# Output stage of a mixture-of-experts kernel: rows of six experts of four batches turned and split during the last expert, turns four batches ahead, last two batches finished by VectorE

## The chip, the cores and the metric

The kernel runs on one core of a Trainium2 chip. The metric is the device time of one launch in microseconds (us). The core has a matrix engine (TensorE, PE in the rows; PEld is its weight load), VectorE (DVE), ScalarE (ACT), GpSimd (POOL) and SyncE (SP), which only issues transfers. The engines run their own instruction streams and meet at semaphores. Matmuls write PSUM, which has eight banks of 512 f32 for each partition; POOL's additions here work in SBUF alone.

## The reference, cut to what matters

`x` has 16 batches (NB) of 128 tokens with 256 features (D). A gated cross-attention comes first and is not touched. Then comes a layer with eight experts (NE) in which each expert picks its 33 best tokens (CAP) of each batch:

```python
scores = softmax(einsum('bsd,ed->bse', x, router_w))
gate_vals, sel_idx = top_k(swapaxes(scores, 1, 2), capacity)
tokens = x[b_idx, sel_idx]
h = gelu(einsum('becd,edh->bech', tokens, w1) + b1)
y = einsum('bech,ehd->becd', h, w2) + b2
out = zeros_like(x).at[b_idx, sel_idx].add(y * gate_vals[..., None])
x = x + tanh(g_ffn[0]) * out
```

The output stage is the last two lines: every expert row is multiplied by its gate, added to its token's row, scaled by `tanh(g_ffn)` and added to `x`.

## The kernel before, in words

The layer's tokens are kept turned: `xsel` holds, for each half `k` of the features (KD = 2 halves of 128), each batch and each of the 264 slots (SLOTS, 8 experts x 33), one column. The order of work is written out by hand for each engine; each block of code below is one engine's instruction stream, and `rounds` (line 85) unrolls the first round of a stage, puts the middle ones into a loop and unrolls the last `tail` ones. f32 accuracy is had by splitting an operand into a rounded high part (f32r) and a low rest, so most products come in three matmuls (`product`, line 1348).

**Expert stage** (`stage_f` of each engine, eight times). PE makes the hidden layer (`hidden`, line 1634) in eight groups into banks 0 to 3, then six small products for the gates (`turn_gates`), then `y`: for `k` = 0 into banks 4 and 5 and for `k` = 1 into banks 6 and 7, eight groups (`m`) of six matmuls each (lines 1661 to 1672). ACT applies the gelu (line 922) and makes the high part of the next weights; DVE splits `h` (lines 1307, 1308), and moves `y` plus its bias back into `xsel` after each `k` (line 1324, semaphore `y_ready`). In the last expert DVE also compares the ranks (line 1300, eight instructions), which gives the selection matrix `hot_t` for the scatter.

**Output stage** (`stage_g`), batch by batch. The 264 slots are cut into three chunks (CHUNKS): experts 0 to 2 and 3 to 5 with 99 rows each, experts 6 and 7 with 66 rows.

1. PE turns a batch back to rows by six transposes (`turn_rows`, line 1678; line 1691): chunks 0 and 1 share a bank, chunk 2 has the next one. Even batches have banks 0 and 1, odd ones 2 and 3, so the turns of a batch wait for the low rows of the batch two earlier.
2. ACT multiplies each chunk by its gate and rounds it to the high row (`high_rows`, line 947, three instructions).
3. DVE subtracts that from the gated row, which gives the low row (`low_rows`, line 1335, three instructions).
4. PE adds the rows to the tokens: six matmuls with `hot_t` (line 1707), high and low part of each chunk, into bank 6 or 7.
5. ACT scales the sum by `tanh(g_ffn)` into `outb` (`scale_out`, line 954), POOL adds `x` (line 670), SP sends the batch to memory (line 535).

What sets the order around the change: on PE the turns stand two batches ahead of the scatter, the batch b + 2 in front of the scatter of b; on ACT the three high rows of b + 2 stand in front of `scale_out` of b:

```python
        high_rows(0, 0)
        high_rows(0, 1)
        def stage_g(i):
            for u in range(4):
                high_rows(*shift(i, u, 2))
                scale_out(i, u)
```

The first turn of all waits for `y_ready` of the last expert: chunk 2 holds experts 6 and 7, so it needs both its halves, but chunks 0 and 1 are of experts that were finished earlier. ACT waits for the last `y_ready` before its first high row. The high and low rows lie where `h` lay in SBUF, and can't be written before `y` is done.

Of the kernel before, what the change touches and what calls it, by code (L numbers as in the profile page):

```python
# [22 lines left out]
P = 128  # L23
# [4 lines left out]
NE = 8  # L28
# [100 lines left out]
def build(nc, x, ctx, g_x, g_f, Wq, bq, Wk, bk, Wv, bv, Wo, bo, router, w1, b1, w2, b2, out):  # L129
# [73 lines left out]
    def b2_col(e, k):  # L203
# [37 lines left out]
    xsel = f("xsel", [P, KD, NB, SLOTS], F32)  # L241
    w1_hi = f("w1_hi", [P, KD, HID], F32R)
    w1_lo = f("w1_lo", [P, KD, HID], F32R)
    w2_hi = f("w2_hi", [P, MH, D], F32R)
# [6 lines left out]
    h_lo = f("h_lo", [P, MH, 2, HALF], F32R)  # L251
    xs_hi = f("xs_hi", [P, KD, ETOK], F32R)
# [32 lines left out]
    yrow_hi = [g_(f"yrow_hi{u}", [P, 3, D], F32R) for u in range(4)]  # L285
    yrow_lo = [g_(f"yrow_lo{u}", [P, 3, D], F32R) for u in range(4)]
    outb = [g_(f"outb{u}", [P, D], F32) for u in range(4)]
    assert g_.at <= f_end, (g_.at, f_end)
# [48 lines left out]
    hotb_ready, parts_ready, yt_done, hot_turned = (sem(n) for n in ("hotb_ready", "turn_ready", "yt_done", "hot_turned"))  # L337
    yhi_ready, ylo_ready, gate_cut_done, gate_ready, hott_ready = (
        sem(n) for n in ("yhi_ready", "ylo_ready", "gate_cut_done", "gate_ready", "hott_ready"))
# [57 lines left out]
    def w1_piece(t, n):  # L397

        return t[:, :, HID // W1_PIECES * n:HID // W1_PIECES * (n + 1)]

# [11 lines left out]
    def _(sp):  # L412
# [129 lines left out]
    def _(pool):  # L542
# [130 lines left out]
        rounds(pool, NB // 4, stage_g)  # L673

    @block.scalar
    def _(act):
# [258 lines left out]
        act.wait_ge(y_ready, KD * NE)  # L935

        def high_rows(i, u):

            b = 4 * i + u
            if within(b, NB):  # L940
                act.wait_ge(gate_ready, b + 1)
                need(act, scat_done, b - 3)
                for j, (e0, e1) in enumerate(CHUNKS):
                    rows = (e1 - e0) * CAP
                    if j != 1:
                        act.wait_ge(yt_done, 2 * b + j // 2 + 1)
                    act.activation(yrow_hi[u][0:rows, j, :], ps[0:rows, 2 * (u % 2) + j // 2, j % 2 * D:j % 2 * D + D], ACT.Copy,  # L947
                                   scale=gate[0:rows, bass.ds(b, 1), j]).then_inc(yhi_ready, 1)

        def scale_out(i, u):  # L950
            b = 4 * i + u
            act.wait_ge(scat_done, b + 1)
# [14 lines left out]
    def _(dve):  # L967
# [329 lines left out]

        def compare_ranks(batches):
# [4 lines left out]
        def stage_f(e):  # L1303
# [18 lines left out]
            for k in range(KD):  # L1322
                dve.wait_ge(y_done, KD * e + k + 1)
# [6 lines left out]
        def low_rows(i, u, j):  # L1330
            b = 4 * i + u
            rows = (CHUNKS[j][1] - CHUNKS[j][0]) * CAP
            dve.wait_ge(yhi_ready, 3 * b + max(j, 1) + 1)

            dve.scalar_tensor_tensor(yrow_lo[u][0:rows, j, :], ps[0:rows, 2 * (u % 2) + j // 2, j % 2 * D:j % 2 * D + D],
                                     gate[0:rows, bass.ds(b, 1), j], f32(yrow_hi[u][0:rows, j, :]),
                                     ALU.mult, ALU.subtract).then_inc(ylo_ready, 1)

        def stage_g(i):
            for u in range(4):  # L1340
                for j in range(3):
# [396 lines left out]
```

## Time and profile before

| | us |
|---|---|
| time, median of 3 runs (413.05 to 414.25) | 413.09 |
| time of the profiled execution | 413.13 |
| its span in the profile | 411.4 |
| PE busy | 376.3 (91%) |
| DVE busy | 303.2 (74%) |
| ACT busy | 259.7 (63%) |
| POOL busy | 183.3 (45%) |

The profile is of one execution. The span is what its records cover; the execution's own time is 1.7 us longer than that. Busy time is the sum over an engine's instructions, and the shares are averages over the whole kernel: the attention, the eight experts and the output stage have different limits, so they can't tell what bounds the output stage. Times in the rows are microseconds from the span's start, unless a column says ns. A matmul row's duration covers its way through the array, so rows that stand one behind the other overlap; the distance from start to start tells the pace.

### The profile page before, as it was taken

The numbers are of one execution on the slowest core, as the hardware profiler recorded it, in microseconds if no ns is written. First come the engines' busy times: TensorE is split into PE (matmuls) and PEld (weight loads), VectorE is DVE, ScalarE is ACT, GpSimd is POOL, SyncE is SP. The second block draws the span as 40 slices with busy tenths as digits, with TensorE's granted clock in tenths as the row PEclk, the third lists the DMA queues.
The fourth block names the chain that finished last, engine by engine and source line by source line (L and its number), as shares of the span: only waits on it lengthen the run. The fifth ranks groups of instructions, "written<-read, shape, count | busy, mean of one in ns | idle before, by whom it ended". The sixth has DMA issues, their size and how long they took to land.

```text
span 411.4 us, 11000 instructions
## 1 busy us (share of the span) xinstructions
PE 376.3 (91%) x3754; PEld 358.3 (87%) x3755; DVE 303.2 (74%) x688; ACT 259.7 (63%) x479; POOL 183.3 (45%) x166
## 2 busy tenths in 40 slices
PE   2899986899999998779999999999999999999895
PEld 1789975888988987459899999999999999999795
DVE  6699987889889888687937658393856739297684
ACT  4389977988888889988515345361535436150795
POOL 3256676877877777658350402205050310500244
PEclk9999997999999999779999999999999999999998
DMA  7547999567858571003068431405033230300022
GB/s 231 169 138 215 276 263 269 159 164 184 212 166 190 162 250 36 32 6 104 0 173 203 144 104 61 143 0 197 7 102 102 91 113 2 100 1 0 25 91 90
DMA packets 44082, 51.18 MB, mean 124 GB/s; under 512 B 3638, under 2 KB 37908, under 8 KB 44052
## 3 DMA queue, kind: packets, MB, share of 16 engines
q1 hardware_dynamic: 42420, 49.22, 41.0%
q10 hardware_dynamic: 1632, 1.57, 1.3%
q8 instruction: 17, 0.28, 0.3%
q14 instruction: 13, 0.11, 0.1%
HBM read 36.95 MB, written 8.45 MB: 110 GB/s over the span
## 4 chain that ended last, share of the span: by engine, by line
PE 67%; DVE 16%; ACT 7%; issue 6%; DMA 1%; POOL 1%; DVEq 1%; ACTq 0%; SPq 0%; POOLq 0%
PE ps L1352 17%; PE ps L1356 17%; PE ps L1354 17%; DVE mneg L1040 5%; PE ps L1422 3%; PE ps L1614 2%; PE ps L1691 2%; PE ps L1707 2%; PE ps L1460 1%; PE ps L1461 1%; ACT yrow_hi L947 1%; PE ps L1523 1%; ACT p L784 1%; DMA wraw<-in_L_xattn_Wk_dram 1%; DVE xn L1004 1%
## 5 line engine op out<-in xcount | busy, mean ns | idle before, releaser
L637 POOL TENSOR_TENSOR w_lo<-w1raw,w_hi 128x2048 fp32r<-128x2048 f32 x7 | 36.4, 5201 | 119.4 <-ACT w_hi L865 119.4
L612 POOL TENSOR_TENSOR p_lo<-p,p_hi 128x512 f16<-128x512 f32 x64 | 74.4, 1169 | 21.4 <-ACT p_hi L792 21.1
L922 ACT ACTIVATE h<-ps,const_t 128x528 f32<-128x528 f32 x64 | 44.8, 700 | 39.6 <-PE ps L1356 35.4
L1352 PE MATMUL ps<-xs_hi,w_hi 128*128 128x264 f32 x256 | 52.7, 284 | 1.2 <-ACT h L922 1.0
L1352 PE MATMUL ps<-h_hi,w_hi 128*128 128x264 f32 x256 | 52.8, 288 | 0.0
L1354 PE MATMUL ps<-xs_lo,w_hi 128*128 128x264 f32 x256 | 52.5, 284 | 0.0
L1356 PE MATMUL ps<-xs_hi,w_lo 128*128 128x264 f32 x256 | 52.5, 283 | 0.0
L870 ACT ACTIVATE w_hi<-w2raw 128x2048 fp32r<-128x2048 f32 x8 | 15.4, 1919 | 58.8 <-PE ps L1356 58.8
L1356 PE MATMUL ps<-h_hi,w_lo 128*128 128x264 f32 x256 | 52.1, 285 | 0.0
L1354 PE MATMUL ps<-h_lo,w_hi 128*128 128x264 f32 x256 | 52.1, 285 | 0.0
L1324 DVE TENSOR_SCALAR xsel<-ps,const_t 128x528 f32 (+1 forms) x16 | 12.3, 767 | 52.2 <-PE ps L1356 52.2
L1308 DVE TENSOR_TENSOR h_lo<-h,h_hi 128x528 fp32r<-128x528 f32 x64 | 46.3, 723 | 2.2
L1040 DVE TENSOR_REDUCE mneg<-ps 128x4 f32<-128x512 f32 x64 | 43.2, 682 | 5.3 <-PE ps L1422 4.5
L784 ACT ACTIVATE p<-ps 128x512 f32<-128x512 f32 x64 | 37.7, 590 | 6.5 <-PE ps L1461 6.4
L1352 PEld LDWEIGHTS ps<-xs_hi,w_hi 128*128 128x128 f32 x256 | 39.6, 188 | 2.2 <-issue 1.9
L792 ACT ACTIVATE p_hi<-p 128x512 f16<-128x512 f32 x64 | 40.3, 629 | 1.1
L1356 PEld LDWEIGHTS ps<-xs_hi,w_lo 128*128 128x128 f32 x256 | 40.0, 189 | 0.0
L1352 PEld LDWEIGHTS ps<-h_hi,w_hi 128*128 128x128 f32 x256 | 39.7, 189 | 0.0
L1354 PEld LDWEIGHTS ps<-xs_lo,w_hi 128*128 128x128 f32 x256 | 39.7, 188 | 0.0
L1354 PEld LDWEIGHTS ps<-h_lo,w_hi 128*128 128x128 f32 x256 | 39.7, 188 | 0.0
L1356 PEld LDWEIGHTS ps<-h_hi,w_lo 128*128 128x128 f32 x256 | 39.6, 188 | 0.0
L1307 DVE CAST h_hi<-h 128x528 fp32r<-128x528 f32 x64 | 28.8, 450 | 14.2 <-ACT h L922 13.4
(201 smaller groups left out, 1034.9 us busy)
## 6 DMA issues: line engine op xcount, KB each, us to landing
w1raw<-in_L_ffn_w_dram SPq DMA_DIRECT2D x8, 1024.0 KB, 4.8
w2raw<-in_L_ffn_w_dram SPq DMA_DIRECT2D x8, 1024.0 KB, 5.3
vring<-vparts SPq DMA_DIRECT2D x8, 400.0 KB, 3.6
qk_scratch<-qparts SPq DMA_DIRECT2D x16, 192.0 KB, 2.7
qk_scratch<-kparts SPq DMA_DIRECT2D x16, 192.0 KB, 2.5
qst<-qk_scratch SPq DMA_DIRECT2D x16, 192.0 KB, 3.1
kst<-qk_scratch SPq DMA_DIRECT2D x16, 192.0 KB, 3.6
hot_t<-rank_rows SPq DMA_DIRECT2D x8, 264.0 KB
```

Of the source, the lines that this page charges most:

```text
L612: pool.tensor_tensor(p_lo[r][:, heads, :], p32[:, g], p_hi[r][:, heads, :], ALU.subtract).then_inc(plo_ready, 1)
L637: pool.tensor_tensor(w1_lo[:], w1raw[:], f32(w1_hi[:]), ALU.subtract).then_inc(w1lo_ready, W1_PIECES)
L784: act.activation(p32[:, g].rearrange("p h t -> p (h t)"), ps[:, g % 2, :], ACT.Exp, scale=float(DK) ** -0.5).then_inc(exp_done, 1)
L792: act.activation(p_hi[r][:, GH * g:GH * g + GH, :], p32[:, g], ACT.Copy).then_inc(phi_ready, 1)
L870: act.activation(w2_hi[:], w2raw[:], ACT.Copy).then_inc(w2hi_ready, 1)
L922: act.activation(h32[m % 2][:], ps[:, 2 * (m % 2):2 * (m % 2) + 2, 0:HALF], ACT.Gelu, bias=b1_col(e, m)).then_inc(gelu_done, 1)
L1040: dve.tensor_reduce(mneg[u % 2][:, GH * g:GH * g + GH], ps[:, 5 + g % 2, :].rearrange("p (h t) -> p h t", h=GH), AX, ALU.max, negate=True) ...
L1307: step.then_wait(dve.tensor_copy(h_hi[:, m], h32[m % 2][:]))
L1308: dve.tensor_tensor(h_lo[:, m], h32[m % 2][:], f32(h_hi[:, m]), ALU.subtract).then_inc(hlo_ready, 1)
L1352: pe.matmul(outs[j], hi, rhs_hi[j], start=first, stop=False)
L1354: pe.matmul(outs[j], hi, rhs_lo[j], start=False, stop=False)
L1356: ins = pe.matmul(outs[j], lo, rhs_hi[j], start=False, stop=last)
```

## The change

Chunks 0 and 1 of a batch are now called its wide rows, chunk 2 its rest.

- **During the last expert.** PE turns the wide rows of batches 0 and 1 in front of the first group of `y` for `k` = 1, and those of batches 2 and 3 in front of its sixth group: sixteen transposes into banks 0 and 2. ACT makes their eight high rows once the last hidden group is done, DVE their eight low rows between its two moves of `y`. PE's last expert is unrolled for that.
- **After it.** PE scatters the wide rows of batches 0 and 1, waits for `y_ready`, and turns the rest of batches 0 to 3. From then on the turns are four batches ahead (AHEAD), behind the scatter of b and not in front of it; ACT has `scale_out` of b in front of the high rows of b + 4.
- **Last two batches** (BY_DVE): DVE takes the scatter's sum from PSUM, scales it and adds `x` in one instruction (`whole_out`), in place of one of ACT and one of POOL. SP sends them on a semaphore of their own.
- **Places.** The high rows and one buffer of low rows lie over `w1_hi` and `w1_lo`, the other low rows over `xs_hi` and `xs_lo`; the scatter goes into banks 4 and 5; the rest of batches 2 and 3 goes into banks 6 and 7 (`row_place`).

The diff, without the moved addresses, the semaphores and the lines that only drop the functions described above (`low_row` is to DVE what `high_row` is to ACT, with the instruction of line 1335; `turn_row` is one transpose of line 1691 into the bank of `row_place`; `scatter` issues the matmuls of line 1707 for the chunks it is given, into bank 4 or 5; POOL's and SP's loops leave out or rename the last two batches):

```diff
+    AHEAD = 4
+    BY_DVE = 2
+
+    def row_place(b, u, j):
+
+        bank = 2 * (u % 2) + j // 2
+        if is_known(b) and b in (2, 3) and j == 2:
+            bank = 6 + b % 2
+        return bank, j % 2 * D
...
+        def high_row(b, u, j, ready):
+            rows = (CHUNKS[j][1] - CHUNKS[j][0]) * CAP
+            bank, at = row_place(b, u, j)
+            act.activation(yrow_hi[u][0:rows, j, :], ps[0:rows, bank, at:at + D], ACT.Copy,
+                           scale=gate[0:rows, bass.ds(b, 1), j]).then_inc(ready, 1)
+
+        def high_wide(i, u):
+            b = 4 * i + u
+            if within(b, NB):
+                need(act, scat_done, b - AHEAD + 1)
+                act.wait_ge(wide_turned, b + 1)
+                high_row(b, u, 0, wide_hi)
+                high_row(b, u, 1, wide_hi)
+
+        def high_rest(i, u):
+            b = 4 * i + u
+            if within(b, NB):
+                act.wait_ge(rest_turned, b + 1)
+                high_row(b, u, 2, rest_hi)
 
         def scale_out(i, u):
             b = 4 * i + u
+            if is_known(b) and b >= NB - BY_DVE:
+                return
             act.wait_ge(scat_done, b + 1)
             need(act, out_landed[u], 16 * i)
-            act.activation(outb[u][:], ps[:, 6 + u % 2, 0:D], ACT.Copy, scale=tg[:, 1:2]).then_inc(scaled_ready, 1)
-
-        high_rows(0, 0)
-        high_rows(0, 1)
+            act.activation(outb[u][:], ps[:, 4 + u % 2, 0:D], ACT.Copy, scale=tg[:, 1:2]).then_inc(scaled_ready, 1)
+
+        act.wait_ge(h_done, MH * NE)
+        act.wait_ge(gate_ready, NB)
+        for u in range(AHEAD):
+            high_wide(0, u)
+        for u in range(AHEAD):
+            high_rest(0, u)
 
         def stage_g(i):
             for u in range(4):
-                high_rows(*shift(i, u, 2))
                 scale_out(i, u)
+                high_wide(*shift(i, u, AHEAD))
+                high_rest(*shift(i, u, AHEAD))
 
...
             for k in range(KD):
+                if k == 1 and is_known(e) and e == NE - 1:
+                    for u in range(AHEAD):
+                        low_wide(0, u)
                 dve.wait_ge(y_done, KD * e + k + 1)
...
+        for u in range(AHEAD):
+            low_rest(0, u)
+
+        def whole_out(i, u):
+
+            b = 4 * i + u
+            dve.wait_ge(scat_done, b + 1)
+            dve.wait_ge(x2_copied[u], 16 * (NB // 4 + 1))
+            dve.wait_ge(out_landed[u], 16 * i)
+            dve.scalar_tensor_tensor(outb[u][:], ps[:, 4 + u % 2, 0:D], tg[:, 1:2], x2_all[:, b, :], ALU.mult, ALU.add).then_inc(last_ready, 1)
 
         def stage_g(i):
             for u in range(4):
-                for j in range(3):
-                    low_rows(i, u, j)
-
-        rounds(dve, NB // 4, stage_g)
+                low_wide(*shift(i, u, AHEAD))
+                low_rest(*shift(i, u, AHEAD))
+                if is_known(i) and 4 * i + u >= NB - BY_DVE:
+                    whole_out(i, u)
+
+        rounds(dve, NB // 4, stage_g, tail=1)
...
+        def turn_wide(b):
+
+            need(pe, wide_lo, 2 * (b - 1))
+            for j in range(2):
+                for k in range(KD):
+                    ins = turn_row(b, j, k)
+            ins.then_inc(wide_turned, 1)
+
+        def turn_rest(b):
+            if b >= AHEAD:
+                pe.wait_ge(rest_lo, b - 1)
+            for k in range(KD):
+                ins = turn_row(b, 2, k)
+            ins.then_inc(rest_turned, 1)
...
+                    if k == 1 and m in (0, 5) and is_known(e) and e == NE - 1:
+
+                        pe.wait_ge(gelu_done, MH * NE)
+                        for b in (0, 1) if m == 0 else (2, 3):
+                            turn_wide(b)
...
+        def scatter_wide(b):
+            pe.wait_ge(wide_lo, 2 * b + 2)
+            need(pe, scaled_ready, b - 1)
+            scatter(b, (0, 1), False)
+
+        def scatter_rest(b):
+            pe.wait_ge(rest_lo, b + 1)
+            scatter(b, (2,), True)
...
-        turn_rows(0)
-        turn_rows(1)
+        pe.wait_ge(y_ready, KD * NE - 1)
+        scatter_wide(0)
+        scatter_wide(1)
+        pe.wait_ge(y_ready, KD * NE)
+        for b in range(AHEAD):
+            turn_rest(b)
+            if b >= 2:
+                scatter_wide(b)
+            scatter_rest(b)
+            if b + AHEAD < NB:
+                turn_wide(b + AHEAD)
+                turn_rest(b + AHEAD)
```

PE at the end of the last expert. Names: `h_hi` and `h_lo` are the hidden layer, `w_hi` and `w_lo` the second weights, `ident` the unit matrix of a transpose. Before, the last `y` product is followed by the branch of the expert loop and the turns of batch 0:

```order
L1352 MATMUL ps<-h_hi,w_hi 128x264 x2
L1354 MATMUL ps<-h_lo,w_hi 128x264 x2
L1356 MATMUL ps<-h_hi,w_lo 128x264 x2
L89 REGISTER_ALU
L89 COMPARE_AND_BRANCH
L1691 MATMUL ps<-ident,xsel 99x128 [waits y_ready,hott_ready]
L1691 MATMUL ps<-ident,xsel 99x128
L1691 MATMUL ps<-ident,xsel 66x128
L1691 MATMUL ps<-ident,xsel 99x128 [waits y_ready]
```

Changed, at the same place the last product is followed by eight scatter matmuls of batches 0 and 1 (`yrow_hi_188` and `yrow_lo_192` are batch 0's rows, 189 and 193 batch 1's) and only then by turns, of 66 rows each:

```order
L1421 MATMUL ps<-h_hi,w_lo 128x264 x2
L1773 MATMUL ps<-yrow_hi_188,hot_t 128x256 [waits wide_lo,y_ready,hott_ready]
L1773 MATMUL ps<-yrow_lo_192,hot_t 128x256
L1773 MATMUL ps<-yrow_hi_188,hot_t 128x256
L1773 MATMUL ps<-yrow_lo_192,hot_t 128x256
L1773 MATMUL ps<-yrow_hi_189,hot_t 128x256 [waits wide_lo]
L1773 MATMUL ps<-yrow_lo_193,hot_t 128x256
L1773 MATMUL ps<-yrow_hi_189,hot_t 128x256
L1773 MATMUL ps<-yrow_lo_193,hot_t 128x256
L1689 MATMUL ps<-ident,xsel 66x128 [waits y_ready]
L1689 MATMUL ps<-ident,xsel 66x128 x7
L1773 MATMUL ps<-yrow_hi_188,hot_t 128x256 [waits rest_lo]
```

The sixteen wide transposes stand further ahead, inside `y` for `k` = 1; the first eight of them between its groups for `k` = 0 and `k` = 1:

```order
L1419 MATMUL ps<-h_lo,w_hi 128x264 x2
L1421 MATMUL ps<-h_hi,w_lo 128x264 x2
L1689 MATMUL ps<-ident,xsel 99x128 [waits gelu_done,y_ready,gate_cut_done]
L1689 MATMUL ps<-ident,xsel 99x128 x7
L1417 MATMUL ps<-h_hi,w_hi 128x264 x2
```

What moved on PE: sixteen transposes from behind the wait for `y_ready` to in front of it, and eight scatter matmuls into that wait.

ACT behind its last gelu (`h`). Before, all high rows (`yrow_hi`) and scaled sums (`outb`) wait for `y_ready`:

```order
L922 ACTIVATE h_136<-ps,const_t 128x528 [waits hlo_ready,h_done]
L947 ACTIVATE yrow_hi_184<-ps,gate 99x256 [waits yt_done,gate_ready,y_ready]
L947 ACTIVATE yrow_hi_184<-ps,gate 99x256
L947 ACTIVATE yrow_hi_184<-ps,gate 66x256 [waits yt_done]
L947 ACTIVATE yrow_hi_185<-ps,gate 99x256 [waits yt_done,gate_ready]
L947 ACTIVATE yrow_hi_185<-ps,gate 99x256
L947 ACTIVATE yrow_hi_185<-ps,gate 66x256 [waits yt_done]
L947 ACTIVATE yrow_hi_186<-ps,gate 99x256 [waits yt_done,gate_ready]
L947 ACTIVATE yrow_hi_186<-ps,gate 99x256
L947 ACTIVATE yrow_hi_186<-ps,gate 66x256 [waits yt_done]
L954 ACTIVATE outb_192<-ps,tg 128x256 [waits scat_done]
```

Changed, the wide rows of batches 0 to 3 (188 to 191; those of 188 stand just ahead of this piece) wait only for their turns, then come the four rests, and the first scaled sum:

```order
L964 ACTIVATE yrow_hi_189<-ps,gate 99x256 [waits wide_turned]
L964 ACTIVATE yrow_hi_189<-ps,gate 99x256
L964 ACTIVATE yrow_hi_190<-ps,gate 99x256 [waits wide_turned]
L964 ACTIVATE yrow_hi_190<-ps,gate 99x256
L964 ACTIVATE yrow_hi_191<-ps,gate 99x256 [waits wide_turned]
L964 ACTIVATE yrow_hi_191<-ps,gate 99x256
L964 ACTIVATE yrow_hi_188<-ps,gate 66x256 [waits rest_turned]
L964 ACTIVATE yrow_hi_189<-ps,gate 66x256 [waits rest_turned]
L964 ACTIVATE yrow_hi_190<-ps,gate 66x256 [waits rest_turned]
L964 ACTIVATE yrow_hi_191<-ps,gate 66x256 [waits rest_turned]
L987 ACTIVATE outb_184<-ps,tg 128x256 [waits scat_done]
L964 ACTIVATE yrow_hi_188<-ps,gate 99x256 [waits wide_turned,scat_done]
```

What moved on ACT: eight of the rows that stood behind `y_ready` stand in front of it, and the scaled sum stands in front of the high rows of the batch four later.

## Rows read from the trace of the kernel before

**Rows 1.** Stretches in the last expert and the output stage: busy us (instructions), granted clock (PEclk).
```profile
core 0: us, PE busy (x) PEld busy (x) DVE busy (x) ACT busy (x) POOL busy (x), PEclk, DMA share, GB/s
...
369.40:381.70 12.30, 12.30 (x107) 12.28 (x104) 8.09 (x19) 0.70 (x1) 0.00 (x0) 1.00 0.00 0
...
386.00:390.00 4.00, 4.00 (x37) 4.00 (x37) 3.39 (x9) 4.00 (x13) 1.47 (x2) 1.00 0.09 33
390.00:400.00 10.00, 10.00 (x85) 9.75 (x85) 8.76 (x21) 10.00 (x30) 5.10 (x7) 1.00 0.26 93
```

**Rows 2.** Chain that ended last, around the end of the last expert: start us, us, what.
```profile
381.38 0.26 PE ps L1356 x2
...
381.66 0.78 DVE xsel L1324
...
382.48 0.58 PE ps L1691 x3
383.06 0.84 ACT yrow_hi L947 x2
...
386.48 0.66 PE ps L1691 x6
387.13 0.71 PE ps L1707 x6
```

**Rows 3.** ACT's timeline in the output stage: start us, us, instructions.
```profile
383.06 2.27 ACT L947 ACTIVATE yrow_hi<-ps,gate 99x256 fp32r<-99x256 f32 x6 [12.77 <-PE ps L1691]
385.64 1.19 ACT L947 ACTIVATE yrow_hi<-ps,gate 99x256 fp32r<-99x256 f32 x3 [0.31 <-PE ps L1691]
386.72 0.47 ACT L954 ACTIVATE outb<-ps,tg 128x256 f32<-128x256 f32 x1
...
405.30 0.67 ACT L954 ACTIVATE outb<-ps,tg 128x256 f32<-128x256 f32 x1
...
407.71 0.47 ACT L954 ACTIVATE outb<-ps,tg 128x256 f32<-128x256 f32 x1 [0.97 <-PE ps L1707]
```

**Rows 4.** All high rows of line 947: duration ns min/median/max, first and last start.
```profile
L947 ACT ACTIVATE yrow_hi<-ps,gate x48: 464/540/663, 383.1 to 404.9; 99x256 fp32r<-99x256 f32 x32, 66x256 fp32r<-66x256 f32 x16
```

**Rows 5.** PE's timeline: `y` of the last expert, then the output stage.
```profile
369.65 0.49 PE L1352 MATMUL ps<-h_hi,w_hi 128*128 128x264 f32 x2
...
386.31 0.82 PE L1691 MATMUL ps<-ident,xsel 128*99 128x128 f32 x6
386.89 0.36 PE L1707 MATMUL ps<-yrow_hi,hot_t 99*128 99x256 f32 x1
...
389.06 0.82 PE L1691 MATMUL ps<-ident,xsel 128*99 128x128 f32 x6
...
405.25 0.38 PE L1707 MATMUL ps<-yrow_hi,hot_t 99*128 99x256 f32 x1 [0.22 <-DVE yrow_lo L1335]
...
406.70 0.39 PE L1707 MATMUL ps<-yrow_hi,hot_t 99*128 99x256 f32 x1 [0.47 <-DVE yrow_lo L1335]
```

**Rows 6.** DVE's timeline from the compared ranks to the last low rows.
```profile
372.58 4.31 DVE L1300 TENSOR_SCALAR hot_t<-hot_t,slot_of 99x1024 fp32r<-99x1024 f32 x8
376.81 0.75 DVE L1324 TENSOR_SCALAR xsel<-ps,const_t 128x528 f32<-128x528 f32 x1
...
383.93 3.84 DVE L1335 SCALAR_TENSOR_TENSOR yrow_lo<-ps,gate,yrow_hi 99x256 fp32r<-99x256 f32 x9 [1.51 <-ACT yrow_hi L947]
...
405.38 1.27 DVE L1335 SCALAR_TENSOR_TENSOR yrow_lo<-ps,gate,yrow_hi 99x256 fp32r<-99x256 f32 x3 [0.18 <-ACT yrow_hi L947]
```

**Rows 7.** All low rows of line 1335: duration ns min/median/max, first and last start.
```profile
L1335 DVE SCALAR_TENSOR_TENSOR yrow_lo<-ps,gate,yrow_hi x48: 469/474/486, 383.9 to 406.2; 99x256 fp32r<-99x256 f32 x32, 66x256 fp32r<-66x256 f32 x16
```

**Rows 8.** POOL's timeline, last additions.
```profile
406.14 1.51 POOL L670 TENSOR_TENSOR outb<-outb,x_all 128x256 f32<-128x256 f32 x2 [0.72 <-ACT outb L954]
408.36 0.72 POOL L670 TENSOR_TENSOR outb<-outb,x_all 128x256 f32<-128x256 f32 x1 [0.71 <-ACT outb L954]
```

More of the change, by code:

```diff
@@ L284, in build @@
     g_ = Map(h_at)
-    yrow_hi = [g_(f"yrow_hi{u}", [P, 3, D], F32R) for u in range(4)]
-    yrow_lo = [g_(f"yrow_lo{u}", [P, 3, D], F32R) for u in range(4)]
     outb = [g_(f"outb{u}", [P, D], F32) for u in range(4)]
-    assert g_.at <= f_end, (g_.at, f_end)
+    assert g_.at <= xs_at
+    over_w1, over_xs = Map(w1_at), Map(xs_at)
+    yrow_hi = [over_w1(f"yrow_hi{u}", [P, 3, D], F32R) for u in range(4)]
+    yrow_lo = [(over_w1 if u == 0 else over_xs)(f"yrow_lo{u}", [P, 3, D], F32R) for u in range(4)]
+    assert over_w1.at <= w1_end and over_xs.at <= f_end
     ps = es.enter_context(nc.psum_tensor("ps", [P, 8, 512], F32))
@@ L1296, in sum_gates, with low_row, low_wide, low_rest @@
             dve.tensor_reduce(gate[0:CROWS, bass.ds(b, 1), :].rearrange("p o j -> p (o j)"), gate_cut[0:CROWS, c], AX, ALU.add).then_inc(gate_ready, 1)
+        def low_row(b, u, j, ready):
+            rows = (CHUNKS[j][1] - CHUNKS[j][0]) * CAP
+            bank, at = row_place(b, u, j)
+            dve.scalar_tensor_tensor(yrow_lo[u][0:rows, j, :], ps[0:rows, bank, at:at + D],
+                                     gate[0:rows, bass.ds(b, 1), j], f32(yrow_hi[u][0:rows, j, :]),
+                                     ALU.mult, ALU.subtract).then_inc(ready, 1)
+        def low_wide(i, u):
+            b = 4 * i + u
+            if within(b, NB):
+                dve.wait_ge(wide_hi, 2 * b + 2)
+                low_row(b, u, 0, wide_lo)
+                low_row(b, u, 1, wide_lo)
+        def low_rest(i, u):
+            b = 4 * i + u
+            if within(b, NB):
+                dve.wait_ge(rest_hi, b + 1)
+                low_row(b, u, 2, rest_lo)
         def compare_ranks(batches):
@@ L1696, in _ @@
-        pe.wait_ge(hott_ready, 8)
-        turn_rows(0)
-        turn_rows(1)
-        for b in range(NB):
-            c = b % 2
-            turn_rows(b + 2)
-            pe.wait_ge(ylo_ready, 3 * b + 3)
-            need(pe, scaled_ready, b - 1)
-            for j, (e0, e1) in enumerate(CHUNKS):
-                rows = (e1 - e0) * CAP
-                for part in (yrow_hi, yrow_lo):
-                    ins = pe.matmul(ps[:, 6 + c, 0:D], hot_t[0:rows, b, j, :], part[b % 4][0:rows, j, :],
-                                    start=(j == 0 and part is yrow_hi), stop=(j == 2 and part is yrow_lo))
-            ins.then_inc(scat_done, 1)
+        rounds(pe, NE, stage_f, tail=1)
@@ new lines, in scatter @@
+        def scatter(b, chunks, last):
+            c = b % 2
+            for j in chunks:
+                rows = (CHUNKS[j][1] - CHUNKS[j][0]) * CAP
+                for part in (yrow_hi, yrow_lo):
+                    ins = pe.matmul(ps[:, 4 + c, 0:D], hot_t[0:rows, b, j, :], part[b % 4][0:rows, j, :],
+                                    start=(j == 0 and part is yrow_hi), stop=(j == 2 and part is yrow_lo))
+            if last:
+                ins.then_inc(scat_done, 1)
+        def scatter_wide(b):
+            pe.wait_ge(wide_lo, 2 * b + 2)
+            need(pe, scaled_ready, b - 1)
+            scatter(b, (0, 1), False)
```

60 lines of the change are left out of this document (20 added, 40 removed).

## Prediction

> **What bounds the kernel now.** First the stretches [rows 1]. In the last expert PE is busy all 12.30 us and ACT 0.70, so PE bounds it and ACT is nearly free. From 386 us on ACT is busy without a gap (4.00 of 4.00, then 10.00 of 10.00), and PE reads busy too; DVE has room. The granted clock is 1.00, the upper level (2.4 GHz), in all three, so no stretch is cold. Two engines that read full can't both be the bound, so I look at starts. PE's turns of successive batches start at 386.31 and, two batches on, at 389.06 [rows 5]: 1.375 us a batch while nothing holds it. ACT's scaled sums start at 386.72 and, thirteen batches on, at 405.30 [rows 3]: 1.43 a batch, four instructions, **0.357 us each**, with no idle time printed; and its durations creep from 0.47 to 0.67, as they do when work queues. So ACT sets the pace, PE could go 4% faster, and 16 batches of four ACT rows are what the stage costs.
>
> The chain shows the entry [rows 2]: last `y` product until 381.63, DVE's move of `y` 0.78, three transposes 0.58, first high row at 383.06. That is 1.43 us in which ACT does nothing. ACT also has a hold behind its sixth row: 383.06 + 6 x 0.357 = 385.20, but the seventh starts at 385.64 [rows 3], 0.44 late. The last high row starts at 404.9 [rows 4]; from there to the end of the span, 411.4, is 6.5: DVE, six matmuls (from 406.70) [rows 5], the scaled sum at 407.71 [rows 3], POOL's addition 408.36 to 409.08 [rows 8], then 2.3 for the transfer and the end.
>
> **The change, part by part.** The sum is made against the profiled execution (413.13, span 411.4), which stands 0.04 from the median of 413.09. About 0.3%, 1.24 us, is what a measurement of this kernel can tell from no change.
>
> *Sixteen transposes move in front of the end of `y`.* They stand on the bounding engine, so they count in full. Six transposes take 0.655 in the chain (0.66 at 386.48) [rows 2], 0.109 each: 16 x 0.109 = **+1.75**. From below: 386.31 to 386.89 [rows 5] is 0.58 for six, 0.097 each, 1.55. From above: three from rest take 0.58 [rows 2], 0.19 each, 3.1. I take 0.109, since PE is warm and running here. `y` then ends at 383.38.
> The Trainium skill ("TensorE: Matmul & The Clock Gate", Back-to-back issue gap) gives a stream of weight load and matmul of 128 columns about 81 ns each. By that estimate the sixteen would cost 1.3 and the time would be 0.45 us lower; the rows of this kernel are 0.097 to 0.109, and the rows are taken.
>
> *Do these turns wait?* `y` of the last expert runs from 369.65 to 381.63 [rows 2, 5] in 16 groups of 0.74, so `k` = 0 ends near 375.7. The first eight turns need no buffer. The next eight come five groups later, near 380.3, and wait for the low rows of batches 0 and 1. Those stand on DVE behind the compared ranks (372.58, 4.31 long) and the first move of `y` (376.81, 0.75) [rows 6]; four low rows at 0.40 (three span 1.27, one lasts 0.474) [rows 6, 7] end at 379.3. One microsecond to spare: cost nothing; if that is used up, each microsecond of lateness costs one.
>
> *DVE's second move of `y` is queued behind eight low rows.* The last four wait for ACT's four high rows, which start about 0.15 after the last turn (381.1), end by 382.4, and DVE is through near 383.4, as `y` ends. A late 0.1 us hides, because PE first scatters the wide rows of batches 0 and 1 (eight matmuls, 0.95 where six take 0.71 [rows 2]): until 384.35, while the move (0.78) ends at 384.2. Then two turns, some 0.45 until their result is there (three took 0.58): first rest on ACT at 384.8. From the end of `y` to ACT's first row: 1.42, before 1.43. **0.0**.
>
> *ACT's rows behind that.* Before, 48 high rows and 13 sums up to the last high row: 60 spacings x 0.357 = 21.4 plus the hold 0.44, and indeed 404.9 - 383.06 = 21.85. After, 8 of the 48 are done early, and one sum fewer stands in front (12): 40 + 12 rows, 51 x 0.357 = 18.2. New hold: the first sum waits for the rest row (0.47), the low row (0.47), two matmuls (0.5) and three handovers, about 1.6 against four rows, 1.43; and the next high row for its turn, 0.1: 0.25 together. 18.45 against 21.85: **-3.4**. The last high row starts at 403.25.
>
> *Does the pace of 1.43 hold?* PE turns b + 4 once DVE has the low rows of b + 2, then scatters b + 1, for which ACT's next sum waits. From the start of the high rows of b + 2: high 0.95, low 0.92, turns 0.66, scatter 0.72 and 0.26 until it is through, 3.5; ACT reaches that sum eleven rows later, 3.93. 0.4 to spare, so ACT stays the bound, at PE's 1.375 a batch or DVE's 1.2.
>
> *The tail.* Let T be the last high row's start. The scatter of batch 14 needs bank 4, which the sum of batch 12 frees: start T + 0.36, 0.67 long [rows 3], T + 1.05. Twelve matmuls, 2 x 0.72 and 0.26: T + 2.75. DVE's last instruction, priced as a low row (0.47, same width, one input in PSUM): T + 3.25, in place of ACT's and POOL's, which took 407.71 to 409.08, 1.4. POOL's last addition (batch 13) ends near T + 2.65, ahead of it. With the same 2.3 behind it: T + 5.6, before T + 6.5: **-0.9**. The four last transfers now start within 1.4 us, before in 4.3; if they crowd each other, up to +0.5.
>
> Sum: 1.75 + 0.0 - 3.4 - 0.9 = -2.55: span 408.85, **time 410.6 us**.
>
> **The rivals.**
> *PE becomes the bound (no change).* If PE stops twice a batch for low rows and restarts cost 0.1 each (three transposes from rest, 0.58, exceed three in a stream, 0.33, by 0.25 [rows 2]; a running weight load hides part of it), a batch costs 1.575, 0.145 more than 1.43; over 12 batches +1.75: 412.35. For it: four ordered waits per batch on PE. Against: before has as many, and ran at 1.375.
> *The ring binds (slower).* The ring of 3.5 has PE's turns in front of a scatter that ACT waits for, where before the sum waited behind the high rows. Beyond 3.93, the batch lengthens by about 1/2.75 of the excess. ACT's queue (0.67 for 0.47) and two restarts would bring it to 3.9. The gain is gone at a batch of 1.64, a ring of 4.5; at 4.8, time 414.4. Nothing in the rows supplies that microsecond.
> *The early rows don't run early.* If ACT's eight rows only start behind `y`, 8 x 0.357 = 2.85 come back: 413.45, no change. The order lets them go; only a late DVE could hold them.
> *More than forecast.* Turns at 0.097, no hold, quicker tail: 409.9.
>
> **How the numbers follow.** The forecast, with the better case, has 0.85; PE as bound 0.09; early rows late 0.02; ring 0.04. The range: down 0.2 for the turns, 0.25 for the holds, 0.4 for the tail, 409.7; up 1.3 for turns as from rest or the transfers and a part of the PE case, 411.8. Faster by over 0.3% (below 411.85) 0.85, within 0.11, slower 0.04.
>
> **What would show it.** Right: `y` ends 1.6 to 2.0 later in the span; ACT's eight rows and DVE's eight lie in front of that, without a hold of PE inside `y`; ACT then has no gap and a pace of 1.43 from about 386.5; DVE ends the chain, not POOL. Wrong: a pace above 1.5 with ACT idle before its sums (ring, or PE), a wait of PE in front of the second eight turns, DVE's second move starting late, or last transfers that take over 2.3.

## The result

The changed kernel takes 410.30 us (median of 5, 409.86 to 411.25), the kernel before 413.09 beside it: a ratio of 0.9935, 95% interval 0.9914 to 0.9956. The forecast was 410.6, between 409.7 and 411.8. The profiled execution of the changed kernel took 411.09 us with a span of 409.2, so it is one of the slower ones of its five, and part of that lies ahead of the change: VectorE's compared ranks start at 372.92 in it, at 372.58 before [rows 6]. From there to the end of the span it is 36.3 us, before 38.8. The **2.5 us** between them are what the change does in these two traces; the sum of the prediction was -2.55.

The chain of waits of the changed kernel (start us, us, what), from the end of `y` for `k` = 0 to the last instruction:

```profile
376.08 0.87 PE ps L1689 x8
...
380.62 0.87 PE ps L1689 x8
...
383.44 0.24 PE ps L1421 x2
383.68 0.95 PE ps L1773 x8
384.63 0.34 PE ps L1689 x2
...
384.99 0.48 ACT yrow_hi L964
...
386.56 0.46 ACT outb L987
...
403.51 0.13 ACT yrow_hi L964
...
403.86 0.65 ACT outb L987
...
404.65 1.69 PE ps L1773 x12
...
406.36 0.48 DVE outb L1400
```

The two groups of eight turns stand inside `y` with no wait ahead of them, 0.109 us a turn. Behind `y` (383.68) come the eight scatter matmuls that fill VectorE's move, two turns, and ScalarE's first row at 384.99. The last high row starts at 403.51, and VectorE ends the chain, where POOL did before [rows 8].

ScalarE's timeline (start us, us, instructions, idle time ahead and what ended it), to be held against [rows 3]:

```profile
376.64 1.57 ACT L964 ACTIVATE yrow_hi<-ps,gate 99x256 fp32r<-99x256 f32 x4 [6.01 <-PE ps L1689]
381.09 1.57 ACT L964 ACTIVATE yrow_hi<-ps,gate 99x256 fp32r<-99x256 f32 x4 [2.88 <-PE ps L1689]
384.99 1.55 ACT L964 ACTIVATE yrow_hi<-ps,gate 66x256 fp32r<-66x256 f32 x4 [2.33 <-PE ps L1689]
386.56 0.47 ACT L987 ACTIVATE outb<-ps,tg 128x256 f32<-128x256 f32 x1
387.06 1.19 ACT L964 ACTIVATE yrow_hi<-ps,gate 99x256 fp32r<-99x256 f32 x3
```

Eight rows run in time that ScalarE had idle. Behind `y` there are two short holds: 384.99 + 4 x 0.357 is 386.42, and the first sum starts at 386.56; the next row could start at 386.92 and starts at 387.06. That is 0.28 together, where 0.25 was forecast.

VectorE's timeline, to be held against [rows 6]:

```profile
372.92 4.31 DVE L1358 TENSOR_SCALAR hot_t<-hot_t,slot_of 99x1024 fp32r<-99x1024 f32 x8
377.15 0.76 DVE L1385 TENSOR_SCALAR xsel<-ps,const_t 128x528 f32<-128x528 f32 x1
377.83 1.65 DVE L1339 SCALAR_TENSOR_TENSOR yrow_lo<-ps,gate,yrow_hi 99x256 fp32r<-99x256 f32 x4
381.97 1.66 DVE L1339 SCALAR_TENSOR_TENSOR yrow_lo<-ps,gate,yrow_hi 99x256 fp32r<-99x256 f32 x4 [2.49 <-ACT yrow_hi L964]
383.72 0.77 DVE L1385 TENSOR_SCALAR xsel<-ps,const_t 128x528 f32<-128x528 f32 x1
```

The first four low rows end at 379.48, 1.1 us ahead of the second eight turns. The second four end at 383.63, and the move of `y`, which stands behind them, starts 0.04 after the last product: VectorE was through 0.05 us before it was needed.

### The profile page after: what moved, and what is told of

It is laid out like the page before. It is cut to its first block, busy times and chain, and to the rows that moved or that the text cites. A ratio compares the mean times of both kernels' runs of the same rounds, so it can differ in the third digit from the quotient of the medians.

```text
span 409.2 us, 10917 instructions
## 1 busy us (share of the span) xinstructions
PE 376.3 (92%) x3755; PEld 358.7 (88%) x3755; DVE 305.2 (75%) x690; ACT 259.0 (63%) x477; POOL 182.0 (44%) x164
## 3 DMA queue, kind: packets, MB, share of 16 engines
q10 hardware_dynamic: 1632, 1.57, 1.3%
## 4 chain that ended last, share of the span: by engine, by line
PE 72%; DVE 13%; ACT 5%; issue 4%; DMA 2%; POOL 1%; SPq 0%; DVEq 0%; ACTq 0%
PE ps L1417 18%; PE ps L1419 18%; PE ps L1421 18%; DVE mneg L1078 5%; PE ps L1487 3%; PE ps L1689 2%; PE ps L1773 2%; PE ps L1679 2%; PE ps L1525 1%; PE ps L1526 1%; PE ps L1588 1%; DMA cin<-in_ctx_dram 1%; PE ps L1436 1%; ACT p L810 1%; DVE o L1156 1%
```

## The experiments

Single executions of one kernel differ by 1 to 3 us, and the point at which the output stage begins wanders with them, so two runs that differ by less than 0.8 us can't be told apart by their medians. The stage itself, from the end of `y` to the end of the span, repeats far better: 25.5 in all four kernels that turned out to leave it alone (the changed kernel, the fourth, sixth and ninth run). So each run is read by three things: its ratio to the kernel before, that stretch, and the distance from the start of one group of PE's turns to the next (its step; the table has the usual one from batch 8 on).

| run | median us | ratio, 95% interval | stretch us | PE's step us |
|---|---|---|---|---|
| before | 413.09 | 1 | 29.8 | 1.44 |
| changed | 410.30 | 0.9935 (0.9914 to 0.9956) | 25.5 | 1.44 |
| 1: ends by ScalarE and POOL | 410.99 | 0.9962 (0.9945 to 0.9979) | 26.2 | 1.44 |
| 2: turns behind `y` | 412.37 | 0.9985 (0.9973 to 0.9996) | 29.3 | 1.44 |
| 3: VectorE sums, ahead | 410.23 | 0.9946 (0.9928 to 0.9965) | 25.9 | 1.37, one in four 1.64 |
| 4: more PE | 410.89 | 0.9942 (0.9923 to 0.9962) | 25.5 | 1.47 |
| 5: VectorE sums, between | 411.10 | 0.9955 (0.9938 to 0.9971) | 25.5 | 1.37 to 1.56 |
| 6: less PE | 410.46 | 0.9929 (0.9903 to 0.9955) | 25.5 | 1.44 |
| 7: half the early rows | 411.05 | 0.9961 (0.9943 to 0.9980) | 26.7 | 1.44 |
| 8: less ScalarE | 409.98 | 0.9933 (0.9908 to 0.9957) | 24.6 | 1.37 |
| 9: four wide banks | 410.44 | 0.9943 (0.9920 to 0.9965) | 25.5 | 1.44 |
| 10: 9 and VectorE sums | 410.62 | 0.9932 (0.9909 to 0.9955) | 25.2 | 1.38, one in four 1.57 or 1.74 |
| 11: 10 and turns ahead | 410.34 | 0.9935 (0.9913 to 0.9958) | 25.9 | 1.38, one in four 1.56 or 1.74 |
| 12: three banks each, VectorE sums | 409.47 | 0.9908 (0.9885 to 0.9932) | 24.9 | 1.37 |

### What each part is worth: runs 1, 2 and 7

**Run 1** gives the last two batches back to ScalarE and POOL.

```diff
-    BY_DVE = 2
+    BY_DVE = 0
```

> The changed kernel with the sums of the last two batches left to ScalarE and GpSimd, as before. Theory (ScalarE sets the pace, the tail is a term of its own): up to the last high row nothing moves; behind it the last scatter is followed by ScalarE's sum (0.48), a handover (0.17) and GpSimd's addition (0.72) in place of VectorE's 0.48, so the time from the last high row to the end of the span goes from 5.7 to 6.5 to 6.6 us, and the kernel is 0.8 to 0.9 us slower than the changed one (about 411.1). Rival (the last four transfers crowd each other, so an earlier sum only waits for the transfer in front of it): 0 to 0.3 us slower.

Its chain ends so:

```profile
402.86 0.65 ACT outb L987
...
403.64 0.97 PE ps L1773 x6
...
404.64 0.48 ACT outb L987
...
405.19 0.72 POOL outb L696
```

From its last high row (402.50) to the end of the span it takes 6.3 us, in the changed kernel 5.7. So VectorE's two instructions are worth 0.6 of the tail's gain, somewhat under what was expected. Of the other 0.2 between this run and the kernel before (6.5) almost nothing lies in the order: POOL's last addition ends 4.1 us behind the last high row in this run (406.63) and 4.2 before (409.08) [rows 8]. The rest lies behind that addition, 2.2 us here and 2.3 before, and why is not shown.

**Run 2** puts the sixteen turns, and the rows that hang on them, behind `y`; all else stays.

```diff
...
-                    if k == 1 and m in (0, 5) and is_known(e) and e == NE - 1:
...
+        for b in range(AHEAD):
+            turn_wide(b)
         pe.wait_ge(y_ready, KD * NE)
         for b in range(AHEAD):
             turn_rest(b)
+        scatter_wide(0)
+        scatter_wide(1)
```

> The changed kernel with the sixteen turns of the wide rows of batches 0 to 3 behind the last y product instead of inside y, everything else four ahead as in the changed kernel. Theory (ScalarE sets the pace): y ends 1.74 us earlier (two times 0.87 in the trace), but eight more ScalarE rows of 0.357 us, 2.85 us, stand behind it, and ScalarE is held once or twice for the low rows of batches 0 and 1 (0.3 to 0.9 us): 1.1 to 2.0 us slower than the changed kernel, about 411.4 to 412.3. Rival (the matrix engine sets the pace of the output stage): it has the same instructions in another order, so 0 to 0.4 us.

The time is 2.0 us above the changed kernel's, and from the compared ranks (372.19) to the end of the span it takes 38.3 us, 2.0 more than 36.3. So the early rows carry four fifths of the gain, and the tail the rest. By itself the lead of four batches makes the entry a little longer: the last high row (404.8) starts 23.6 behind the end of `y`, before 23.3 [rows 2, 4]. The chain there:

```profile
383.60 0.69 PE ps L1688 x4
...
384.32 0.85 ACT yrow_hi L964 x2
...
385.19 2.06 DVE yrow_lo L1339 x5
...
387.30 0.52 PE ps L1767 x2
...
387.84 0.45 ACT outb L987
```

A turn waits for low rows, and the first sum waits behind five low rows of VectorE in a row.

**Run 7** takes half the dose: batches 0 and 1 early, 2 and 3 behind `y`.

```diff
...
-                    if k == 1 and m in (0, 5) and is_known(e) and e == NE - 1:
+                    if k == 1 and m == 0 and is_known(e) and e == NE - 1:
...
         for b in range(AHEAD):
+            if b > 1:
+                turn_wide(b)
             turn_rest(b)
```

> Half the dose: only batches 0 and 1 have their wide rows turned, split and waiting before the end of y; those of batches 2 and 3 come with their rests behind it. ScalarE theory: y ends 0.87 us earlier (8 turns x 0.109), and four more ScalarE rows stand behind it, 4 x 0.357 = 1.43, so +0.56 against the changed kernel, time about 410.9, with the stretch from the end of y to the end of the span at 26.9 (25.5 + 1.43). PE theory: PE's work is the same in both, so the stretch grows by the 0.87 alone and the time stays at 410.3.

The stretch grew by 1.2, not 1.43, and not by the 0.87 of the PE theory. The missing 0.2 is the hold of 0.28: with eight rows and not four in front of it, the first sum (386.26) comes just 8 x 0.357 after ScalarE's first row behind `y` (383.40), so it waits for nothing. From the compared ranks the kernel takes 36.6, 0.3 above the changed one; the second half of the dose is worth that little because it brings the hold with it.

### Which engine sets the pace: runs 6, 8, 4 and 9

In the prediction ScalarE sets the pace of 1.43 and PE could go at 1.375. Runs 6, 8 and 4 make one engine lighter or heavier and leave the others alone; run 9 gives PE more buffers.

**Run 6**, PE lighter by one matmul a batch:

```diff
...
+            scatter(b, (2,), True, (yrow_hi,) if 4 <= b < 12 else (yrow_hi, yrow_lo))
```

> The changed kernel, with the low part of the rest's product left out of the scatter of batches 4 to 11 (eight matmuls in all, 0.12 us each; that part of the sum is missing in the output). Theory A (ScalarE sets the pace): PE gains nothing; its batch stays 1.44, the 0.12 appears as a longer hold at its turns (six turns 0.77 from start to start, not 0.65), time within 0.3 us of 410.3. Theory B (PE sets the pace): the batch falls to ScalarE's 1.425 at least, ScalarE's instructions stop growing (0.47 to 0.50 us each, where the changed kernel's sums reach 0.65), and the eight batches give up to 0.15 in the pace and 0.15 more in the tail.

**Run 8**, ScalarE lighter by half a row a batch:

```diff
...
+                high_row(b, u, 2, rest_hi, D if is_known(b) and b < AHEAD else P)
```

> The changed kernel, with ScalarE's rest row cut to 128 of its 256 columns from batch 4 on (the other half of these high rows keeps what an earlier batch left there, so the split of those columns is not the batch's own). One ScalarE instruction in four gets shorter by about 0.1 us, and nothing is added anywhere. Theory A (ScalarE sets the pace): the batch falls from 1.44 to PE's 1.375, six turns take 0.58 from start to start, ScalarE's instructions stop growing (0.46 to 0.50 us); 11 steps x 0.068 = 0.75, and about 0.1 in the last rest row: time about 409.5, the stretch behind y 24.7. Theory B (PE sets the pace): the steps stay 1.44 with ScalarE idle before its sums, time 410.2 or above. Theory C (the ring): its chain has one instruction of 0.1 less over two batches, so the step falls by 0.05 at most.

PE's turns (timeline) in the changed kernel:

```profile
390.32 0.88 PE L1689 MATMUL ps<-ident,xsel 128*99 128x128 f32 x6
391.75 0.89 PE L1689 MATMUL ps<-ident,xsel 128*99 128x128 f32 x6
393.20 0.89 PE L1689 MATMUL ps<-ident,xsel 128*99 128x128 f32 x6
```

with PE lighter (run 6):

```profile
390.00 0.89 PE L1689 MATMUL ps<-ident,xsel 128*99 128x128 f32 x6
391.44 0.90 PE L1689 MATMUL ps<-ident,xsel 128*99 128x128 f32 x6
392.88 0.90 PE L1689 MATMUL ps<-ident,xsel 128*99 128x128 f32 x6
```

and with ScalarE lighter (run 8):

```profile
395.74 0.82 PE L1689 MATMUL ps<-ident,xsel 128*99 128x128 f32 x6
397.11 0.82 PE L1689 MATMUL ps<-ident,xsel 128*99 128x128 f32 x6
398.49 0.82 PE L1689 MATMUL ps<-ident,xsel 128*99 128x128 f32 x6
```

A lighter PE changes nothing: 1.44, and the time that it no longer needs is spent waiting ahead of its turns. A lighter ScalarE lets PE go at 1.37, its groups shorten from 0.89 to 0.82, and the stretch falls by 0.9, more than in any other run. So **ScalarE sets the pace, and PE is the next bound, at 1.37**; both were steps of the prediction. That gain was expected in the time as well (409.5): it came to 409.98 with a ratio like the changed kernel's, so at that size only the stretch shows it.

ScalarE's sums of the output stage (durations ns min/median/max, first and last start), of the changed kernel, of run 6 and of run 8:

```profile
L987 ACT ACTIVATE outb<-ps,tg x14: 467/560/645, 386.6 to 404.3; 128x256 f32<-128x256 f32 x14
```
```profile
L987 ACT ACTIVATE outb<-ps,tg x14: 473/559/647, 386.2 to 404.1; 128x256 f32<-128x256 f32 x14
```
```profile
L987 ACT ACTIVATE outb<-ps,tg x14: 464/469/526, 386.4 to 403.5; 128x256 f32<-128x256 f32 x14
```

Where ScalarE is the bound its durations grow to 0.65; where it is not their median stays at 0.47 and the longest is 0.53. That is also why its starts (1.425 apart) and PE's steps (1.44) differ: the starts run ahead of the work, by 0.018 a batch. The stretch from 390 to 400 us (busy us of PE, PEld, DVE, ACT, POOL) of the changed kernel and of run 8:

```profile
390.00:400.00 10.00, 10.00 (x85) 9.66 (x84) 8.63 (x22) 10.00 (x30) 5.10 (x7) 1.00 0.26 93
```
```profile
390.00:400.00 10.00, 10.00 (x89) 9.98 (x89) 9.16 (x23) 10.00 (x31) 5.45 (x8) 1.00 0.28 98
```

PE and ScalarE read 10.00 in both. The weight load tells them apart: 9.66 where PE is held, 9.98 where it is the bound. The Trainium skill ("Perfetto Trace Analysis", Identifying the Most-Contended Engine) takes the load's busy share, beside the arithmetic done, and not the matmuls' busy share to judge TensorE's headroom, and these two traces agree. For ScalarE it takes the plain share as a fair measure; here 10.00 stands in run 8 too, where ScalarE waits (from 394.66 on the row behind a sum starts 0.39 to 0.44 after it, in the changed kernel 0.36), because its instructions overlap by 0.11 (0.47 long, 0.357 apart) and cover the wait. Here the growing duration decided, not the share.

**Run 4**, PE heavier by one small matmul behind the scatter of batches 4 to 11:

```diff
...
             scatter_rest(b)
+            if 4 <= b < 12:
+                idle_products(1, 6, 24)
```

> The changed kernel with one small matmul of 24 columns more (unused result) on the matrix engine behind the scatter of each of batches 4 to 11; six such matmuls take 0.25 us in the expert stage, so 0.04 to 0.05 us each. Theory (ScalarE sets the pace, the matrix engine has 0.055 us to spare per batch): the start of the scaled sums stays 1.43 us apart over those batches, time within 0.1 us of the changed kernel. Rival (the matrix engine sets the pace): 1.47 to 1.48 us apart, 0.3 to 0.4 us slower.

PE's timeline there (weight loads are PEld):

```profile
392.90 0.28 PE L1774 MATMUL ps<-yrow_lo,hot_t 66*128 66x256 f32 x1
...
393.02 0.19 PE L1465 MATMUL ps<-head_row,ident_b 128*128 128x24 bf16 x1
393.02 0.65 PEld L1690 LDWEIGHTS ps<-ident,xsel 128*99 128x99 f32 x6
393.06 0.88 PE L1690 MATMUL ps<-ident,xsel 128*99 128x128 f32 x6
```

The step rose to 1.47, 0.10 above PE's free 1.375, although the added matmul stands only 0.04 ahead of the next. The turns' first load starts with it (393.02) and has a matmul of 24 columns to hide under, where it had one of 256; the group takes 0.88 as if held. That this load makes up the other 0.06 is argued from these rows, not tried by itself. So the dose was larger than meant, and PE set the pace. The stretch stayed 25.5 all the same, because ScalarE's queue took up the eight steps of 0.03: its sums, grown to 0.59, fall back to 0.47 at the end. On its own this run couldn't tell the theories apart.

**Run 9** gives the wide rows four banks, so their turns wait for the low rows of four batches earlier.

```diff
+        if is_known(b) and b < AHEAD:
+            return 2 * (u % 2) + j // 2 if j < 2 or b < 2 else 4 + b, j % 2 * D
+        return ((0, 2, 6, 7)[u] if j < 2 else (1, 3, 1, 3)[u]), j % 2 * D
...
```

> The changed kernel with four banks for the wide rows (0, 2, 6, 7) in place of two: a batch's wide turns wait for the low rows of the batch four earlier, not two earlier. Nothing is added or taken from any engine. Theory A (ScalarE's queue sets 1.44; PE's hold of 0.07 at its first turn is only where that shows): PE's hold moves elsewhere and the pace stays 1.44, the stretch from the end of y to the end of the span stays at 25.5, time 410.3 within 0.3. Theory C (the ring of turn, high row, low row and turn, two batches long, sets the pace): its hold goes, PE runs at 1.375, the stretch falls by 0.7 to 24.8, time 409.6.

No change: the step is 1.44, the stretch 25.5. PE's hold went from the first turn to the rest's turns, whose ring still had two banks, and ScalarE's sums grow to 0.69, not 0.65. So the wide ring isn't the bound. A run with both rings deeper and ScalarE left as it is was not made. What speaks against any ring is that ScalarE's durations grow, and run 3 below: both of its rings have the two banks of the changed kernel, ScalarE is lighter and VectorE heavier, and three of its steps in four are 1.37.

### Can ScalarE's load go to VectorE: runs 3, 5, 10, 11 and 12

VectorE has 1.2 us of work in a batch of 1.44. In these runs it takes ScalarE's and POOL's part of batches 3, 7 and 11 as it does for the last two (`whole_out`), which leaves ScalarE 15 instructions in four batches, 1.35 us a batch.

**Run 3**, each such sum ahead of the next batch's low rows:

```diff
...
+                if u == 3 or is_known(i) and 4 * i + u >= NB - BY_DVE:
+                    whole_out(i, u)
                 low_wide(*shift(i, u, AHEAD))
                 low_rest(*shift(i, u, AHEAD))
```

> The changed kernel with the sum of every fourth batch (3, 7, 11, and 14 and 15 as in the change) on VectorE in one instruction, so that ScalarE has 15 rows per four batches instead of 16. Theory (ScalarE sets the pace at 1.43 us a batch): ScalarE could go at 1.34, the matrix engine is the next limit at 1.375 to 1.39; the pace falls to about that and the kernel is 0.4 to 0.6 us faster than the changed one, about 409.8. Rival A (the matrix engine already sets 1.43): pace unchanged, 0.0. Rival B (VectorE, with 13 rows of 0.40 us and their waits per four batches, becomes the bound): pace 1.45 or more, 0.2 us or more slower.

The forecast missed: the stretch is 25.9, not shorter. Its timeline around the sum of batch 7:

```profile
396.20 0.86 PE L1693 MATMUL ps<-ident,xsel 128*99 128x128 f32 x6
396.42 0.47 DVE L1403 SCALAR_TENSOR_TENSOR outb<-ps,tg,x_all 128x256 f32<-128x256 f32 x1
...
397.04 0.36 PE L1777 MATMUL ps<-yrow_hi,hot_t 99*128 99x256 f32 x1
```

PE goes at 1.37 for three batches, and in the fourth its scatter starts 0.84 behind its turns, not 0.58, as it waits for the bank that VectorE's sum frees. The sum stands behind the three low rows of batch 10 in VectorE's order, so it comes a batch late. Three steps gain 0.07 each and the fourth gives 0.2 back.

**Run 5** puts the sum between wide and rest rows, and the rests get four banks; **run 10** puts it ahead of the wide rows, with the four wide banks of run 9; **run 11** adds turns ahead of the first sum.

```diff
...
                 low_wide(*shift(i, u, AHEAD))
+                if is_known(i) and i == NB // 4 - 1:
+                    if u > 1:
+                        whole_out(i, u)
+                elif u == 2:
+                    whole_out(i, 3)
                 low_rest(*shift(i, u, AHEAD))
```

> VectorE takes the sums of batches 3, 7 and 11 as in the third run, but now between a batch's two wide low rows and its rest row, a place it reaches 0.4 us earlier in its own order, and the rests have four banks (1, 3, 6, 7), so no turn waits for the delayed rest row. ScalarE is left with 15 instructions in four batches, 1.35 us a batch. Theory A (ScalarE sets the 1.44 of the steady state; PE alone could go at 1.375; what ate the gain of the third run was one scatter in four that waited for VectorE's sum, a step of 1.64): PE's turns start 1.36 to 1.39 apart from batch 6 on with no step above 1.5, the stretch from the end of y to the end of the span is about 0.7 us shorter than the changed kernel's 25.5 (10 steps x 0.068), time about 409.6 us, 0.7 below the changed kernel's. Theory B (PE itself needs 1.44, four ordered waits a batch): steps stay 1.44, the stretch 25.5, time 410.3. Theory C (the ring of turn, high row, low row and turn): VectorE's extra 0.4 lengthens one step in four, which stays at 1.55 or more, time 410.2 or above.

> Four banks for the wide rows, and VectorE takes the sums of batches 3, 7 and 11 ahead of the wide low rows three batches later. ScalarE is lighter (1.35 us a batch) and the 0.2 us by which VectorE falls behind after such a sum holds no wide turn any more. Theory A: PE sets the pace, 1.375, with at most 0.1 lost once in four batches at a rest's turn: 10 steps x 0.068 less 0.2 in all = 0.5, the stretch 25.0, time about 409.8. If a step of 1.5 or more stays once in four, VectorE still holds something (which, its row must show), and the stretch stays at 25.5, time 410.3.

> As the one before, and PE turns the wide rows of batches 4 and 5 right behind the four rests, in the time in which it waits for the first low rest rows (1.0 us), and the rests of batches 4 and 5 no longer wait for those of 2 and 3. Theory A: PE has a lead of 0.87 us over ScalarE and VectorE, so its 1.375 stops being the bound until ScalarE has used that up, ScalarE goes at 1.35: 0.2 below the run before, time about 409.6. If ScalarE's sums wait for the scatter all the same, the lead is lost at the first sum, and the time is that of the run before.

All three missed in the same way, each at the place where two banks were left. In run 5 the sum at 397.91 makes VectorE late for the wide rows of the next batch, and PE's step there is 1.54 (398.07 to 399.61). In run 10 (timeline) the wide turns are free and the rest's are held:

```profile
396.37 0.48 DVE L1402 SCALAR_TENSOR_TENSOR outb<-ps,tg,x_all 128x256 f32<-128x256 f32 x1 [0.21 <-PE ps L1781]
396.77 2.82 DVE L1341 SCALAR_TENSOR_TENSOR yrow_lo<-ps,gate,yrow_hi 99x256 fp32r<-99x256 f32 x7
...
398.08 0.41 PE L1695 MATMUL ps<-ident,xsel 128*66 128x128 f32 x2 [0.17 <-DVE yrow_lo L1341]
```

VectorE runs nine low rows without a gap behind the sum (until 400.38; the piece shown ends sooner), so it is 0.2 late for more than a batch, and PE, which now is the bound, has no 0.2 to give. In run 11 PE's lead was used up at once: the step from batch 6's turns to batch 7's is 2.1.

**Run 12** gives both kinds of rows three banks and unrolls the loops of ScalarE and VectorE.

```diff
...
+        if b < AHEAD:
+            return 2 * (u % 2) if j < 2 else (1, 3, 7, 6)[b], j % 2 * D
+        return (0, 2, 6)[(b - 4) % 3] if j < 2 else (1, 3, 7)[(b - 4) % 3], j % 2 * D
...
-        rounds(act, NB // 4, stage_g, tail=1)
+        rounds(act, NB // 4, stage_g, tail=NB // 4 - 1)
...
```

> Three banks for the wide rows (0, 2, 6) and three for the rests (1, 3, 7), in turn, so both kinds of turn wait for the low rows of the batch three earlier; VectorE takes the sums of batches 3, 7 and 11 between the wide low rows and the rest; the loops of ScalarE and VectorE in the output stage are unrolled. Theory A (ScalarE sets the 1.44; what kept the gain away in the runs with VectorE's sums was that each left one of the two rings two banks deep, where VectorE's 0.4 us held PE once in four batches): no step of PE's turns above 1.45 from batch 6 on, most 1.37 to 1.38, the stretch from the end of y to the end of the span 24.7 (25.5 less 9 x 0.07, less 0.13 for the step of 1.57 at the loops' entry), time about 409.5 us. Rival (VectorE's extra work takes back what ScalarE's gives, wherever it stands): steps of 1.5 or more stay once in four, the stretch 25.4 or more, time 410.3.

PE's turns there:

```profile
389.42 0.82 PE L1695 MATMUL ps<-ident,xsel 128*99 128x128 f32 x6
391.07 0.82 PE L1695 MATMUL ps<-ident,xsel 128*99 128x128 f32 x6
392.44 0.82 PE L1695 MATMUL ps<-ident,xsel 128*99 128x128 f32 x6
393.81 0.82 PE L1695 MATMUL ps<-ident,xsel 128*99 128x128 f32 x6
```

Of the eleven steps of its trace the first is 0.89, nine are 1.37 or 1.38, and one, which ends at 391.07, is 1.65: there a scatter waited for the bank of VectorE's first sum. The stretch is 24.9 (24.7 expected), the time 409.47, the ratio 0.9908 (0.9885 to 0.9932). It is the fastest of all, 4.4 us below the kernel before on its chip (413.87). Against the changed kernel the ratios' intervals overlap, so that it beats that one too rests on the stretch, 0.6 us shorter.

## Why the prediction was right

Its sum, term by term, against the trace of the changed kernel:

| term | forecast | measured |
|---|---|---|
| sixteen turns in front of the end of `y` | +1.75 | +1.74 (2 x 0.87) |
| end of `y` to ScalarE's first row | 0.0 (1.42) | -0.1 (383.68 to 384.99, 1.31) |
| first to last high row | -3.4 (18.45) | -3.3 (384.99 to 403.51, 18.5) |
| last high row to the end | -0.9 (5.6) | -0.8 (403.51 to 409.2, 5.7) |
| sum | -2.55 | -2.5 |

Three of the four terms were off by 0.1, not all the same way, so the sum came out closer than its parts. The medians differ by 2.8; that they lie within 0.3 of the sum says little, since the interval of the ratio is about 0.9 us either way.

- **The turns' price.** 0.109 us each, the row that was taken. The Trainium skill's 81 ns for such a pair ("TensorE: Matmul & The Clock Gate", Back-to-back issue gap) is not what these turns take. By it the first term would have been 1.3, an estimate, and the trace has 1.74.
- **Early rows.** They ran inside `y` with no hold of PE, 1.1 us to spare at the second eight turns (forecast 1.0), and VectorE's second move wasn't delayed, with 0.05 to spare. Run 2 shows that these rows carry 2.0 of the 2.5.
- **The pace.** ScalarE at 1.43 and PE able to go at 1.375: runs 6 and 8. The rival that PE sets it is out by run 6; that the ring of turn, high and low row does, by run 9 for the wide rows and by run 3's steps of 1.37 with both rings unchanged.
- **Mis-sized.** The two turns behind `y` give their result in 0.36 us, not 0.45; the tail gained 0.8, not 0.9, 0.6 of it by VectorE (run 1). The four last transfers hardly crowded each other: the last instruction ends at 406.84, and 2.4 us follow (2.3 before, 2.2 in run 1), so that cost 0.2 at most.
- **Not seen ahead.** The steps of PE hold one of 1.56 in the changed kernel (393.20 to 394.76), which runs 1, 2, 6, 7 and 9 have too, at the same place; ScalarE's sums go on 1.42 to 1.43 apart across it (392.42, 393.85, 395.27). In run 12, with the loops unrolled, there is none at that place, but runs 3, 10 and 11 have 1.37 to 1.38 there with their loops as they were, so what makes it stays open.
- **The expectations that failed** (runs 3, 5, 10 and 11) took a lighter ScalarE for a gain without asking what VectorE's 0.4 would make late. Among the runs with VectorE's sums PE's 0.07 a batch came through only in run 12, where no ring had two banks; its loops were unrolled too, and what each of the two gave was not tried apart.

## What to carry to other kernels

Work that stands behind a wait only because of one of its inputs can be cut by input: the part whose inputs are ready costs the bounding engine its own time (1.74 here) and saves the next stage's bound more (2.85 here, eight rows of 0.357). Where two engines read 100% busy, look for the one whose durations grow (0.47 to 0.65 here), and make one of them lighter: the step of the other tells which was held. When work goes from the bounding engine to one with room, count how deep the buffers are behind its new place; with two, a delay of 0.2 us came back as a hold once in four batches.

## What the runs showed of the hardware

- Profiled executions of kernels that are the same up to that point reach the compared ranks between 370.9 us (run 9) and 373.5 (run 5), 2.6 us apart; from there to the end, the changed kernel, runs 4, 6 and 9 take 36.3 each. Medians of five to twelve executions inherit that; a stretch of the trace doesn't.
- A matmul of 24 columns between longer ones cost 0.10 us a batch, 0.04 by its own place; the other 0.06 is put down, without a run of its own, to the weight load behind it, which had less to hide under (run 4).
- ScalarE's recorded duration grew while it was the bound: the same instruction took 0.47 at the first batch and 0.65 twelve batches on, and no more than 0.53, with a median of 0.47, in run 8, where PE was the bound.
